# Paged attention: keys gathered transposed by page, values gathered by row from GpSimd

**Trace summary.** How to read it: one execution, slowest core, us unless ns; L and a number is a source line. 1 busy time by engine, 2 the same in 40 slices (tenths; PEclk the granted TensorE clock), 3 DMA queues, 4 the chain that set the end, 5 groups by cost and what they waited for, 6 DMA issues and landing times. The chain is left out here.

```text
span 1300.0 us, 32416 instructions
## 1 busy us (share of the span) xinstructions
PE 1233.9 (95%) x7192; PEld 1064.2 (82%) x7192; DVE 885.0 (68%) x2170; ACT 751.3 (58%) x2018; POOL 725.0 (56%) x835
## 2 busy tenths in 40 slices
PE   4896999999999999999999999999999999999876
PEld 2565888888888888888888888888888888888664
DVE  5764676777666676777666667777766667677456
ACT  3221666666666666666666666666666666666342
POOL 3344656555666556555666555555566555655236
PEclk9998899999999999999999999999999999999989
DMA  7676333333333333333333333333333333332012
GB/s 251 221 277 215 122 105 105 110 117 118 117 118 119 121 105 101 111 117 118 117 118 120 120 100 103 115 117 118 118 117 120 121 101 101 116 117 77 1 33 97
DMA packets 97723, 156.57 MB, mean 120 GB/s; under 512 B 21913, under 2 KB 54810, under 8 KB 96674
## 3 DMA queue, kind: packets, MB, share of 16 engines
q1 hardware_dynamic: 97698, 156.30, 36.4%
HBM read 145.71 MB, written 10.51 MB: 120 GB/s over the span
## 5 line engine op out<-in xcount | busy, mean ns | idle before, releaser
L969 POOL TENSOR_SCALAR prob<-prob,rsum 128x640 f32<-128x640 f32 x256 | 201.5, 804 | 353.3 <-DVE rsum L1068 353.3
L860 ACT CAST pt_hi<-ring 128x512 fp32r<-128x512 f32 x320 | 188.0, 588 | 208.8 <-PE ring L769 208.8
L997 DVE TENSOR_TENSOR pt_lo<-ring,pt_hi 128x512 fp32r<-128x512 f32 x320 | 220.9, 690 | 79.8 <-ACT pt_hi L860 74.0
L913 ACT ACTIVATE prob<-score,nbias,rms 128x640 f32<-128x640 f32 x256 | 237.0, 926 | 25.5 <-DVE nbias L1062 25.4
L1058 DVE CUSTOM_DVE_ANT_0 score<-slot,mask 128x640 f32<-128x640 f32 x256 | 208.8, 816 | 2.5 <-PE slot L800 2.5
L769 PE MATMUL ring<-ident,prob 128*128 128x128 f32 x1280 | 191.5, 273 | 0.0
L769 PEld LDWEIGHTS ring<-ident,prob 128*128 128x128 f32 x1280 | 157.2, 141 | 35.2 <-issue 0.2
L154 PE MATMUL slot<-w_hi,x1ts 128*128 (+1 forms) x512 | 178.9, 349 | 3.0 <-PEq L182 3.0
L156 PE MATMUL slot<-w_hi,x1ts 128*128 (+1 forms) x512 | 174.0, 340 | 0.0
L155 PE MATMUL slot<-w_lo,x1ts 128*128 (+1 forms) x512 | 172.8, 337 | 0.0
L945 POOL TENSOR_TENSOR qk_rot<-qk_cos,qk_sin 128x640 f32<-128x640 f32 x64 | 99.8, 1559 | 85.6 <-DVE qk_sin L1037 85.6
(11 more groups left out here) (160 smaller groups left out, 2580.2 us busy)
## 6 DMA issues: line engine op xcount, KB each, us to landing
kv<-in_kv SPq DMA_DIRECT2D x1024, 32.0 KB, 1.6
x1ts<-x1t_scratch SPq DMA_DIRECT2D x64, 512.0 KB, 3.3
mask<-mask_scratch SPq DMA_DIRECT2D x64, 320.0 KB, 4.3
raw<-in_weights SPq DMA_DIRECT2D x63, 320.0 KB, 3.9
rope<-rope_scratch SPq DMA_DIRECT2D x64, 256.0 KB, 4.1
wc<-in_adapter_w SPq DMA_DIRECT2D x8, 1024.0 KB, 6.3
x1t_scratch<-x1t SPq DMA_DIRECT2D x8, 512.0 KB, 4.2
raw_a<-in_weights SPq DMA_DIRECT2D x9, 320.0 KB, 6.1
```

The costliest lines, as they stand in the source:

```text
L860: nc.scalar.copy(pt_hi[u][:, :], ring[kt % 2][:, :]).then_inc(ev[f"pt_hi_out{kt}"], 1)
L913: nc.scalar.activation(prob[i0][:, h, :], score[h % 2][:, :], ACT.Exp, bias=nbias[:, h:h + 1], scale=rms[i0][:, h:h + 1], accum_out=psum_r ...
L969: last = nc.gpsimd.tensor_scalar(prob[i0][:, h, :], prob[i0][:, h, :], rsum[:, h:h + 1], 1.0, ALU.mult, ALU.mult)
L997: nc.vector.tensor_tensor(pt_lo[u][:, :], ring[kt % 2][:, :], pt_hi[u][:, :].bitcast(F32), ALU.subtract).then_inc(ev[f"pt_lo_out{kt}"], 1)
```

**Old kernel.**

- time, median of three (lowest to highest): 1295.05 us (1293.29 to 1295.41)
- profiled execution: its time, its span: 1301.86 us, 1300.0 us
- busy, of the span: TensorE / weight loads: 1233.9 us (95%) / 1064.2 us (82%)
- busy: VectorE / ScalarE / GpSimd: 885.0 us (68%) / 751.3 us (58%) / 725.0 us (56%)
- 140 to 1260 us: TensorE busy, granted clock: 1105.5 of 1120 us, 0.99
- 140 to 1260 us: DMA engines' share: 0.33
- GpSimd idle before the normalisation (L969), waiting for rsum: 353.3 us in 64 waits
- page loads (L168), from SyncE: 1024 of 32 KB, 1.6 us to landing

**Computes.**

```python
q = _rope(_rmsnorm(x @ Wq.T, q_norm_w), pos)      # 8 x 128 tokens, 32 heads of 128
k = _rope(_rmsnorm(x @ Wk.T, k_norm_w), pos)      # 8 heads of 128
v = x @ Wv.T
kc = k_cache[block_table].reshape(bsz, 512, HK, D)  # 16 pages of 32 tokens per sequence
vc = v_cache[block_table].reshape(bsz, 512, HK, D)
k_all, v_all = concat([kc, k], 1), concat([vc, v], 1)
scores = einsum('bqhd,bkhd->bhqk', q, repeat(k_all, 4)) * SCALE   # masked beyond cache_seqlens
o = einsum('bhqk,bkhd->bqhd', softmax(scores), repeat(v_all, 4))
return o.reshape(bsz, 128, 4096) @ Wo.T
```

**Patch.** The cache lies in DRAM in another layout: keys by head and page transposed (128 numbers by 32 tokens), values by head and token in rows of 128. SyncE loads each page of keys straight into kraw as 128 partitions by 32 columns, and the transposes of TensorE and one wait go. Values come by four indirect gathers of 128 rows each, issued by GpSimd at the head of its step, with row numbers that VectorE computes once in the first layer and GpSimd copies to a small tile in every step. The semaphores of the last layer are those of the first, counted on from a base.

```diff
-            sp.dma_start(kv[PSIZE * (j % PPT):PSIZE * (j % PPT + 1), j // PPT, :],
-                         t["kv"][bass.ds(hk, 1), bass.ds(page, 1)].rearrange("a b t n -> (a b t) n")
-                         ).then_inc(s_kv, 16)
+            sp.dma_start(kraw[:, PSIZE * j:PSIZE * (j + 1)],
+                         t["k_pages"][bass.ds(hk, 1), bass.ds(page, 1)].rearrange("a b d n -> (a b d) n")
+                         ).then_inc(s_k, 16)
...
+def gather_values(nc, t, rows, vraw, s_v):
...
+    for c in range(CT):
+        nc.gpsimd.indirect_dma_start(vraw[:, c, :], None, t["v_rows"],
+                                     bass.IndirectOffsetOnAxis(rows[:, c:c + 1], 0)).then_inc(s_v, 16)
...
         @block.sync
-                    load = load_pages(nc, sp, t, shared, b, hk, kv[p], s_kv[p])
-                    sp.wait_ge(ev["kc_put"], st.past())
-                    sp.wait_ge(ev["v_out"], st.past())
+                    load = load_pages(nc, sp, t, shared, b, hk, kraw[p], s_k[p])
+                    sp.wait_ge(ev["kc_lo"], st.past())
...
         @block.tensor
-                    elif st.has(0, STEPS):
-                        pe.wait_ge(ev["kn_lo" if kt else "kc_lo"], st.past())
+                    elif kt and st.has(0, STEPS):
+                        pe.wait_ge(ev["kn_lo"], st.past())
...
-                if st.has(1, STEPS):
-                    pe.wait_ge(s_kv[st.parity(1)], st.loads(1, NPP))
-                    pe.wait_ge(ev["pt_lo_out4"], st.past(-1))
-                    for c in range(CT):
-                        last = nc.tensor.transpose(ring[0][:, c * 128:(c + 1) * 128], kv[i1][:, c, 0:D], ident[:, :])
-                    last.then_inc(ev["kc_put"], 1)
...
         @block.scalar
-                    act.wait_ge(ev["kc_put"], st.past())
-                    nc.scalar.copy(kt_hi[:, 0:L], ring[0][:, :]).then_inc(ev["kc_hi"], 1)
+                    act.wait_ge(s_k[st.parity()], st.loads(0, NPP))
+                    act.wait_ge(ev["s_put3"], st.past(-1))
+                    nc.scalar.copy(kt_hi[:, 0:L], kraw[i0][:, :]).then_inc(ev["kc_hi"], 1)
...
         @block.gpsimd
+                if st.has(0, STEPS) and st.has(2, STEPS):
+
+                    at = st.number(lambda v: (v + 2) * CT)
+                    nc.gpsimd.tensor_copy(rows[i0][:, :], row_table[:, bass.ds(at, CT)]).then_inc(ev["rows_out"], 1)
+                    pool.wait_ge(ev["rows_out"], st.past())
+                    pool.wait_ge(ev["v_out"], st.past())
+                    st.hold()
+                    gather_values(nc, t, rows[i0], vraw[i0], s_v[i0])
                 if st.has(1, STEPS):
 
                     pool.wait_ge(ev["k_parts"], st.past(1))
...
-                    pool.wait_ge(s_kv[st.parity(1)], st.loads(1, NPP))
+                    pool.wait_ge(s_v[st.parity(1)], st.loads(1, CT))
...
-                    nc.gpsimd.tensor_copy(v_hi[i1][:, 0:CT, :], kv[i1][:, :, D:2 * D])
+                    nc.gpsimd.tensor_copy(v_hi[i1][:, 0:CT, :], vraw[i1][:, :, :])
...
         @block.vector
-                    nc.vector.tensor_tensor(kt_lo[:, 0:L], ring[0][:, :], kt_hi[:, 0:L].bitcast(F32), ALU.subtract).then_inc(ev["kc_lo"], 1)
+                    nc.vector.tensor_tensor(kt_lo[:, 0:L], kraw[i0][:, :], kt_hi[:, 0:L].bitcast(F32), ALU.subtract).then_inc(ev["kc_lo"], 1)
```

More of the change, by code:

```diff
@@ L66, with __init__ @@
 class Step:
-    def __init__(self, eng, value, par, spare=None):
-        self.eng, self.value, self.par, self.spare = eng, value, par % 2, spare
+    def __init__(self, eng, value, par, spare=None, base=0):
+        self.eng, self.value, self.par, self.spare, self.base = eng, value, par % 2, spare, base
         self.fixed = isinstance(value, int)
@@ L88, in past @@
         if self.fixed:
-            return max(self.value + d + 2, 1)
+            return self.base + max(self.value + d + 2, 1)
         if d not in self.later:
-            self.later[d] = self.eng.snap(self.value + (d + 2))
+            self.later[d] = self.eng.snap(self.value + (self.base + d + 2))
         return self.later[d]
@@ L103, in loads, with run_steps @@
         return 16 * dmas * ((self.value + d) // 2 + 1) if self.fixed else self.eng.snap((self.value + (d - p + 2)) * (8 * dmas))
-def run_steps(eng, first, loop_first, loop_end, end, body, spare=None):
+def run_steps(eng, first, loop_first, loop_end, end, body, spare=None, base=0):
     for i in range(first, loop_first):
-        body(Step(eng, i, i, spare))
+        body(Step(eng, i, i, spare, base))
     with eng.Fori(loop_first // 2, loop_end // 2) as pair:
         for u in range(2):
-            body(Step(eng, eng.snap(pair * 2 + u), u, spare))
+            body(Step(eng, eng.snap(pair * 2 + u), u, spare, base))
     for i in range(loop_end, end):
-        body(Step(eng, i, i, spare))
+        body(Step(eng, i, i, spare, base))
 def names(stem, n):
@@ L127 @@
     "dve": "base_out ct_lo_out logit_sum top_out logit_out alpha_mul total_out rtotal_out alpha_out zs_out x1_out x1t_lo tab_out",
-    "pool": "xb_out w_lo_a x1b_out",
+    "pool": "xb_out x1b_out w_lo_a",
 }
 ATTENTION_EVENTS = {
-    "pe": f"proj q_put kc_put kn_put wo_done {names('s_put', G)} {names('pt_put', KT)} {names('pv', KT)}",
+    "pe": f"proj q_put kn_put wo_done {names('s_put', G)} {names('pt_put', KT)} {names('pv', KT)}",
     "act": f"vn_out sq_k sq_out k_rot_out o_hi_out q_hi kc_hi kn_hi w_hi_out {names('exp', G)} {names('pt_hi_out', KT)}",
@@ L134 @@
            f"{names('pt_lo_out', KT)}",
-    "pool": "ms rms_out qk_sum norm v_hi_out v_out w_lo_out",
+    "pool": "rows_out ms rms_out qk_sum norm v_hi_out v_out w_lo_out",
 }
@@ L157, in split3, with load_pages @@
     return done
-def load_pages(nc, sp, t, shared, b, hk, kv, s_kv, first=0, n=NPP):
+def load_pages(nc, sp, t, shared, b, hk, kraw, s_k, first=0, n=NPP):
     _, pages = nc.values_load_multi_w_load_instructions(
@@ L232, in first_layer @@
         seq_f = sb("seq_f", [128, B])
+        page_i = sb("page_i", [128, B * CT], I32)
+        row_f = sb("row_f", [128, B * CT])
+        quarter = sb("quarter", [128, 1])
         tok = sb("tok", [128, 1])
@@ L268, in first_layer @@
         s_w0, s_rows, s_wide, s_consts = sem("s_w0"), sem("s_rows"), sem("s_wide"), sem("s_consts")
-        s_ids = sem("s_ids")
-        s_v, s_prior, s_sin, s_router = sem("s_v"), sem("s_prior"), sem("s_sin"), sem("s_router")
+        s_ids, s_pages, s_rows_out = sem("s_ids"), sem("s_pages"), sem("s_rows_out")
+        s_chain, s_prior, s_sin, s_router = sem("s_v"), sem("s_prior"), sem("s_sin"), sem("s_router")
         block = ctx.enter_context(nc.Block())
@@ L294, in body @@
                     sp.dma_start(lora_b[:, :], t["lora_b"]).then_inc(s_w0, 16)
+                    sp.dma_start(page_i[:, :], t["page_of_row"]).then_inc(s_pages, 16)
                 if st.has(1, AHEAD):
@@ L326, in body @@
                     u, quarter = divmod(st.value, B // 2) if st.fixed else (1, p)
-                    load_pages(nc, sp, t, shared, u, 0, shared.kv[u], shared.s_kv[u], NPP // 4 * quarter, NPP // 4)()
+                    load_pages(nc, sp, t, shared, u, 0, shared.kraw[u], shared.s_k[u], NPP // 4 * quarter, NPP // 4)()
                 if st.fixed and st.value == B - 1:
@@ L445, in _ @@
                 pool.sem_inc(s, 1)
+            pool.sem_inc(ev["res_out"], B + 1)
             nc.gpsimd.memset(ident[:, :], 0.0).then_inc(s_consts, 1)
@@ L493, in _ @@
             run_steps(pool, 0, 4, B, END, body)
+            pool.wait_ge(s_rows_out, 1)
+            for u in two:
+                nc.gpsimd.tensor_copy(shared.rows[u][:, :], shared.row_table[:, u * CT:(u + 1) * CT]).then_inc(s_rows_out, 1)
+            pool.wait_ge(s_rows_out, 3)
+            for u in two:
+                gather_values(nc, t, shared.rows[u], shared.vraw[u], shared.s_v[u])
         @block.vector
@@ L503, in chain @@
                 count[0] += 1
-                ins.then_inc(s_v, 1)
-                dve.wait_ge(s_v, count[0])
+                ins.then_inc(s_chain, 1)
+                dve.wait_ge(s_chain, count[0])
             dve.wait_ge(s_consts, 3)
@@ L552, in _ @@
             angles()
+            dve.wait_ge(s_pages, 16)
+            chain(nc.vector.tensor_copy(row_f[:, :], page_i[:, :]))
+            chain(nc.vector.tensor_scalar(quarter[:, :], tok[:, :], float(PSIZE), None, ALU.is_ge))
+            for g in range(2, PPT):
+                chain(nc.vector.scalar_tensor_tensor(out=quarter[:, :], in0=tok[:, :], scalar=float(g * PSIZE), in1=quarter[:, :],
+                                                     op0=ALU.is_ge, op1=ALU.add))
+            chain(nc.vector.tensor_scalar(row_f[:, :], row_f[:, :], quarter[:, :], float(PSIZE), ALU.subtract, ALU.mult))
+            chain(nc.vector.tensor_scalar(row_f[:, :], row_f[:, :], tok[:, :], None, ALU.add))
+            for hk in range(HK):
+                last = nc.vector.tensor_scalar(shared.row_table[:, hk * B * CT:(hk + 1) * B * CT], row_f[:, :],
```

(42 more changed lines are left out.)

**Forecast.** TensorE was taken to bound attention before the change; afterwards gathers at 4.9 us, 1.8 us over the margin, less slack, cost 1.5 us in each of 64 steps, 96 us. Forecast 1385 us, 80% range 1285 to 1450.

**After the run.** Run time went up by 14.1%.

The changed kernel takes 1478.53 us (median of four, 1475.76 to 1480.78) against 1294.17 us: a ratio of 1.141, 95% interval 1.1376 to 1.1444, so 184 us slower. The forecast was 1385 us. A step of attention takes 19.8 us in place of 17.2 us.

The account below looks back on a forecast made before the run.

Parts of the forecast that it names:

- the loop: GpSimd's gathers delay qk_rot, rms, ScalarE's k_rot, pt_hi casts and exponentials, rsum and the normalisation, growing one for one; 1.5 us a step.
- the sign: Whole kernel: slower 0.74, faster 0.20, within 0.2% 0.06.
- a margin of 3.1 us: GpSimd ahead of qk_rot: row copy and four gathers may take about 3.1 us before k_rot is late.
- the idle time before the normalisation: GpSimd's 5.63 us idle there does not help, since it comes after the point where the gathers delay k_rot.
- last link: Behind k_rot in order stand the pt_hi casts and the exponentials, until rsum and the normalisation.
- the size of the gathers: Head of GpSimd's step: four gathers 2.2 to 4.7 us, copy 0.2 us; upper bound taken, 4.9 us.
- the casts of ScalarE and VectorE stay: Attention step: these casts remain, with SBUF in place of PSUM as source; no time was put on this.
- slack in ScalarE's order: ScalarE in each step: a few tenths of a us taken off the 1.8 us over the margin, leaving 1.5 us.
- SyncE has no slack: SyncE's 16 page issues and loads fill its step without a wait; only its lead of some 10 us can be used.
- The counter-case: Gathers under 3.1 us together, TensorE keeps its saving, SyncE's period limits: about 1284 us, not 1272; chance of faster 0.20.

**Why the prediction had the loop right and its size short by half.**

**The main cause.** The changed kernel is 184 us slower (1478.53 against 1294.17 us) because GpSimd issues four value gathers at the head of every step, ahead of qk_rot, inside a closed loop: normalisation, split of the values, gathers, qk_rot, rms, k_rot on ScalarE, the casts of the probabilities that stand behind it in ScalarE's order, VectorE's subtractions and score maxima, rsum, and the next normalisation. The same gathers moved behind w_lo, into the time in which GpSimd waits for rsum, gave 1316.89 us: 162 of the 184 us are the place and not the work. With no gathers in the steps the kernel took 1315.17 us, and with two of four 1322.97 us in one run.

**Right: which path, and the sign.** The prediction named this loop, said that it grows one for one with the gathers once a margin of 3.1 us (1.14 us of idle time before qk_rot, 1.96 us before k_rot) is used up, and that the idle time before the normalisation would not help. In the trace qk_rot starts 0.02 us behind the last gather and k_rot 0.08 us behind rms, and two gathers less shortened the period from 19.8 to 17.3 us. Its last link was another than the prediction named: it put ScalarE's casts and exponentials there, and the trace shows VectorE without idle time from the first of its subtractions behind k_rot (745.19 us) to rsum (748.54 us).

**Wrong: the size of the gathers. This step cost the forecast most.** They were put at 4.9 us with the row copy, from GpSimd's slowest small operation, 1.18 us each. A gather occupies GpSimd for only 0.95 us (1.11 us the first), 3.95 us for four, but 0.30 us pass between one and the next, and 0.85 us between the row copy and the first, 1.75 us together: with the copy, 5.86 us pass from the end of v_lo to qk_rot. The prediction had no term for these hand-overs. The Trainium skill, "DMA: Bandwidth & Descriptors", Latency and other measured facts, gives about 1 us for the first byte of a DMA that GpSimd issues, and calls it emission overhead; the 0.95 us for which a gather holds GpSimd is of that size, and the gaps of the trace come on top.

**Wrong: the normalisation was taken as unchanged.** The prediction said that the casts of ScalarE and VectorE stay, with SBUF in place of PSUM as source, and put nothing in its sum for that. But the normalisation, 3.14 us before, took 3.58 us, because VectorE's kt_lo (the subtraction that makes the low part of the cached keys), which overlaps it, now reads two operands in SBUF where one was in PSUM. In one step its four instructions took 0.81, 0.80, 0.82 and 1.25 us, and kt_lo ran beside the fourth. With the keys transposed by TensorE again, kt_lo reading PSUM and the gathers kept, the normalisation took 3.13 us, kt_lo 681 in place of 996 ns, the period fell from 19.77 to 19.30 us, and the kernel took 1446.21 us in one run: about 30 us of the loss. The Trainium skill, "SBUF — State Buffer", Who interferes with whom, says that a VectorE instruction with two SBUF inputs contends with a GpSimd instruction that reads SBUF. The traces agree: in the changed kernel both lengthened. In the kernel with the late gathers one kt_lo took 2.87 us while the normalisation beside it kept its 3.14 us.

**The sum again.** One step took 17.16 us in the trace before and 19.77 us in the trace after, 2.61 us more: from the start of the normalisation to the end of v_lo 0.45 us more, from there to qk_rot 4.71 us more (5.86 in place of 1.15), to the end of rms 0.06 us more, to k_rot 1.88 us less (0.08 in place of 1.96), and from k_rot to the next normalisation 0.73 us less (4.47 in place of 5.20). In that last stretch ScalarE waited 0.23 and 0.50 us for TensorE's transposes before, and not after. The forecast had 4.9 less 3.1 less 0.3 of slack in ScalarE's order, which is 1.5. The slack behind k_rot was larger than it said, and by luck this hid part of the two errors above. The first and last normalisations of the two traces are 1076.4 and 1244.1 us apart, 168 us more over 63 steps, where 96 us were forecast. The forecast time, 1385 us, is also 6 us under 1295 plus 96, for which it gives no reason.

**Missed: the start of the stage.** The values of the first two steps are eight more gathers, issued when the first layer has ended and the other engines wait. The first normalisation came 14 us later; 9.9 us of that is the later start of the stage. The prediction counted gathers in the steps alone. No run took these eight out.

**Missed: SyncE, in its detail.** The prediction saw that SyncE has no slack, but took its period as unchanged. With no gathers in the steps SyncE's loop took 17.43 us with the new key loads, and TensorE waited for x1ts (19.2 us in all), so what dropping the transposes frees shows only while SyncE's lead lasts: 16.74 us a step over the first 20, 17.39 us over the 43 behind them. With half of the key pages left out as well the kernel took 1288.52 us at 16.73 us a step. The counter-case, 1284 us with cheap gathers, was therefore out of reach: without gathers in the steps the kernel took 1315.17 us, and less the 10 us of its late start that is an estimate of 1305 us.

The rival that the key loads cost the time by their packets (196146 on SyncE's queue in place of 97698) fell with 1315.17 us without gathers. What they do cost is SyncE's longer period, a few us in that kernel: its 63 steps took 6.3 us more than before the change.

**What to carry to other kernels.**

In this loop GpSimd's idle time was worth something only behind the instruction that the others wait for. So put new work of an in-order engine into the gap that its own longest wait leaves, here behind w_lo, where 162 us of 184 went. Count for each DMA that GpSimd issues the gap that follows it and the hand-over ahead of the first, and count those that fill the pipeline ahead of the first step. Before work is taken off the busiest engine, look at the queue engine: one that never waits, as SyncE here, can keep the step at its own period (17.43 us in the kernel without gathers in its steps, 16.73 us with half of its page loads left out).

**What the runs showed of the hardware that was not expected.**

- One gather of 128 rows of 512 bytes holds GpSimd for 0.94 to 0.95 us and is followed by 0.30 us in which GpSimd starts nothing before the next; the first of a step takes 1.11 us and starts 0.85 us after the small copy that it waits for. This was the same in every kernel that had them; the first of the eight ahead of the stage took 1.22 us.
- VectorE's 128x512 subtraction took 681 ns with one operand in PSUM, 996 ns on average with both in SBUF, and 2258 ns on average in the kernel with the late gathers, where single ones took between 0.69 and 2.90 us. That kernel still ran in 1316.89 us, against 1315.17 us for the one without gathers in its steps, where the median was 1.02 us.
- After an idle time of 2.16 us TensorE's 512-column matmuls took 0.63 us in place of 0.40 us for some 3 us, and started about 0.43 us apart in place of 0.23 us: the lower of its two clock levels, 1.2 GHz. The granted clock was 0.53 from 746.0 to 749.3 us. In the next step, behind 1.25 us of idle time, they stayed at 0.40 us. The granted clock over the stage was 0.96 in place of 0.99. TensorE is not in the loop read off above, so this should cost little here, but no run tests it.

The timeline of TensorE in the changed kernel:

```profile
746.03 0.93 PE L865 MATMUL ring<-ident,qk_rot 128*128 128x128 f32 x4 [2.16 <-DVE pt_lo L1031]
...
747.18 0.63 PE L155 MATMUL o_bank<-pt_lo,v_hi 128*128 128x512 f32 x1
747.61 0.63 PE L156 MATMUL o_bank<-pt_hi,v_lo 128*128 128x512 f32 x1
...
749.93 0.39 PE L156 MATMUL slot<-w_hi,x1ts 128*128 x1
```
